# Two attentions and two expert stages on eight cores: the ends of both attentions in another order

### Which function is being tuned?

```python
x = x + attn_a(layernorm(x), ...)   # softmax(q) over features, softmax(k) over tokens,
                                    # context = k^T v, out = q context Wo + bo, then layernorm(xn + out)*gamma + beta
x = x + ffn(layernorm(x), ...)      # logits = x Wr + br, top 2 of 8 experts, gate = softmax of the two logits
                                    # out += gate_e * (((x W1 + b1) * silu(x W2 + b2)) W3 + b3), hidden 2730
x = x + attn_b(layernorm(x), ...)   # causal, 16 half-heads: y1 - lambda*y2, rms-normed rotary q and k, then Wproj
x = x + ffn(layernorm(x), ...)
```

### What does the change do?

In the first attention the variance of a row is taken by one VectorE instruction in place of two ScalarE ones, and scatters of the first two groups are issued for one tile (two scatters) after each row tile from the ninth on. The weights of the second attention are loaded in 12 blocks, each when its ring place is free in the last expert, where before three loads waited for the last hidden matmul. In the second attention the late pieces are set closer, so that they end before the last unit of a query tile; scatters are issued for one tile after a unit; and the ring places 12 to 23 are loaded as heads of the last query tile finish (before, places 12 to 15 after the last scores). The last four tiles have a new order on all engines: output projections are not held up by the routing of the tile before.

```diff
-EARLY = (tuple(range(12)), (0, 1, 2, 3, 4, 5, 12, 13, 14, 15))
+EARLY = (tuple(range(12)), (0, 1, 2, 3, 4, 5) + tuple(range(12, 24)))
...
@@ first attention, GpSimd
-            if t == 10:
-                self.r_scatter(e, 0, 0)
-            elif t == 14:
-                self.r_scatter(e, 0, 1)
-        for g in range(2, NG):
-            self.r_scatter(e, 0, g)
+            if t >= 8:
+                self.r_scatter(e, 0, t - 8)
+        for lc in range(8, NLC):
+            self.r_scatter(e, 0, lc)
...
@@ first attention, ScalarE and VectorE
-        e.wait_ge(s("a_ss"), t + 1)
-        n = a.did(e.activation(self.xvar[b], self.sx[b][:, 0:1], AF.Square))
-        a.after(n)
-        n = a.did(e.activation(self.xvar[b], self.xvar[b], AF.Identity, scale=-1.0, bias=self.sx[b][:, 1:2]))
-        a.after(n)
-        n = a.did(e.activation(self.xrs[b], self.xvar[b], AF.Ln, bias=self.epst[:, 0:1]))
+        e.wait_ge(s("a_nv"), t + 1)
+        n = a.did(e.activation(self.xrs[b], self.xvar[b], AF.Ln, bias=self.epst[:, 0:1], scale=-1.0))
...
         e.bn_aggr(self.zmv[b][:], self.a_bn[:]).then_inc(s("a_var2"), 1)
+        if t >= 1:
+            self.a_vector_nv(e, t - 1)
...
+    def a_vector_nv(self, e, t):
+        s, b = self.s, t % 2
+        e.wait_ge(s("a_ss"), t + 1)
+        if t >= 2:
+            e.wait_ge(s("a_xn2"), t - 1)
+        e.scalar_tensor_tensor(self.xvar[b], self.sx[b][:, 0:1], self.sx[b][:, 0:1], self.sx[b][:, 1:2], ALU.mult,
+                               ALU.subtract).then_inc(s("a_nv"), 1)
...
@@ end of the first expert stage, GpSimd
-            if f == 0 and j == NEXP * UNITS + RING - UNITS + NHK - 1:
-                e.wait_ge(s("f_hmm"), NHK * NEXP)
+            if f == 0 and j == NEXP * UNITS:
                 flag = self.load_flag(g)
                 with e.If_cmp(flag, 0, "IS_EQ"):
-                    self.b_weights(e, "bWk", self.wkT, "pre_wk")
-                    self.b_weights(e, "bWq", self.wqT, "pre_wq")
-                    self.b_weights(e, "bWv", self.wvT, "pre_wv")
+                    for k in range(12):
+                        self.f_free(e, NEXP * UNITS + k)
+                        self.b_early(e, k)
...
@@ second attention, late pieces and GpSimd
-        k, at = (hp * 2 + m_) * (4 * qt + 4) + kt, [5 + p * (n - 6) // 31 for p in range(32)]
+        k, at = (hp * 2 + m_) * (4 * qt + 4) + kt, [5 + p * (n - 20) // 31 for p in range(31)]
...
         for sg, qt, hp, m_, kt in self.b_steps():
-            if kt == 4 * qt + 3:
-                self.b_pool_unit(g, qt, hp, m_)
-            late = self.b_late(qt, hp, m_, kt)
-            if late and late[1] == 10:
-                self.r_scatter(e, 1, qt - 1)
-        e.wait_ge(s("b_smm"), 320)
-        for j in EARLY[1][6:]:
-            self.f_unit(e, 1, j)
-        self.r_scatter(e, 1, 3)
-        self.r_scatter(e, 1, 4)
+            if kt < 4 * qt + 3:
+                continue
+            self.b_pool_unit(g, qt, hp, m_)
+            if qt >= 2 and hp < 2:
+                self.r_scatter(e, 1, (qt - 2) * 4 + hp * 2 + m_)
+            if qt < NLT - 1:
+                continue
+            e.wait_ge(s("b_smm"), sg + 1)
+            for j in (12 + hp, 20 + hp) if m_ == 0 else (16 + hp,):
+                self.f_unit(e, 1, j)
+            if hp == 3:
+                self.r_scatter(e, 1, 8 + 2 * m_)
+                self.r_scatter(e, 1, 9 + 2 * m_)
+        for lc in range(12, NLC):
+            self.r_scatter(e, 1, lc)
...
@@ second attention, last tiles, TensorE
-        for n in range(12, NLC):
-            if n + 1 < NLC:
-                self.b_tensor_turn(e, n + 1)
-            self.b_tensor_out(e, n, 0)
-            self.b_tensor_out(e, n, 1)
-            if n > 12:
-                self.b_tensor_route(e, n - 1)
-        self.b_tensor_route(e, NLC - 1)
+        self.b_tensor_turn(e, 13)
+        self.b_tensor_outs(e, 12)
+        self.b_tensor_turn(e, 14)
+        self.b_tensor_outs(e, 13)
+        self.b_tensor_turn2(e, 12)
+        self.b_tensor_turn(e, 15)
+        self.b_tensor_outs(e, 14)
+        self.b_tensor_logits(e, 12)
+        self.b_tensor_turn2(e, 13)
+        self.b_tensor_outs(e, 15)
+        self.b_tensor_logits(e, 13)
+        self.b_tensor_turn2(e, 14)
+        self.r_place(e, 1, NG - 2, P[2][:, 512:1024])
+        self.b_tensor_logits(e, 14)
+        self.b_tensor_turn2(e, 15)
+        self.b_tensor_logits(e, 15)
         self.r_place(e, 1, NG - 1, P[2][:, 512:1024])
...
@@ the same, VectorE (ScalarE likewise)
+        self.b_vector_row(v, 12)
+        self.b_vector_row(v, 13)
+        self.r_take(v, 1, 12, bank)
+        self.b_vector_row(v, 14)
+        self.r_take(v, 1, 13, bank)
+        self.r_rank(v, 1, NG - 2)
+        self.b_vector_row(v, 15)
+        self.r_take(v, 1, 14, bank)
+        self.r_slot(v, 1, NG - 2, bank)
+        self.r_take(v, 1, 15, bank)
+        self.r_rank(v, 1, NG - 1)
+        self.r_slot(v, 1, NG - 1, bank)
```

More of the change, by code:

```diff
@@ L370, in r_vector, with r_scatter @@
             self.r_slot(v, f, NG - 1, bank)
-    def r_scatter(self, e, f, g):
+    def r_scatter(self, e, f, lc):
         s, r = self.s, self.R[f]
+        g = next(g for g, (lo, hi) in enumerate(GROUPS) if lo <= lc < hi)
         e.wait_ge(s("r_idx"), f * NG + g + 1)
-        if g == 0:
+        if lc == 0:
             e.wait_ge(s("f_slot0"), 16 * (f + 1))
[L377 to L382, removed]
+        for c in range(2):
+            k = c * NLC + lc
+            e.indirect_dma_start(
+                out=self.dt["slots"][:], out_offset=bass.IndirectOffsetOnAxis(ap=r.idx[:, k:k + 1], axis=0),
+                in_=self.rowsrc[:, k * 4:k * 4 + 4], in_offset=None).then_inc(s("f_rows"), 16)
     def a_buffers(self):
@@ L860, in a_vector @@
                 self.a_vector_tile(v, t)
+            elif t == NLC:
+                self.a_vector_nv(e, NLC - 1)
             if t >= 3:
@@ L966, in f_sync, with f_free @@
                             in_=dt["slots"][ex * REG + 512:ex * REG + CAP, :]).then_inc(s(f"f_tab{b}"), 16)
[L968 to L972, removed]
+    def f_free(self, e, g):
+        s = self.s
         if g >= RING:
@@ L980, in f_unit @@
                 e.wait_ge(s("f_ymm"), NST * (n + 1))
+    def f_unit(self, e, f, j):
+        s, dt = self.s, self.dt
+        ex, i = divmod(j, UNITS)
+        g = f * NEXP * UNITS + j
+        self.f_free(e, g)
         src = dt["W12"][ex, i] if i < NHK else dt["W3"][ex, i - NHK]
@@ L1466, in b_reload, with b_weights, b_early @@
                     ).then_inc(self.s(f"b_r{t % 2}"), 16)
-    def b_weights(self, e, name, dest, sem):
-        e.dma_start(out=dest.rearrange("p (c d) -> p c d", c=4),
-                    in_=self.dt[name].rearrange("p (c d) -> p c d", c=4)).then_inc(self.s(sem), 16)
+    def b_weights(self, e, name, dest, sem, c):
+        e.dma_start(out=dest[:, c * 2048:(c + 1) * 2048],
+                    in_=self.dt[name][:, c * 2048:(c + 1) * 2048]).then_inc(self.s(sem), 16)
+    def b_early(self, e, k):
+        name, dest, sem = (("bWk", self.wkT, "pre_wk"), ("bWq", self.wqT, "pre_wq"), ("bWv", self.wvT, "pre_wv"))[k // 4]
+        self.b_weights(e, name, dest, sem, k % 4)
     def b_pool(self, g):
@@ L1486, in b_pool @@
         e.wait_ge(s("b_vmm"), NLC)
-        self.b_weights(e, "bWp", self.wpT, "b_wp")
+        for c in range(4):
+            self.b_weights(e, "bWp", self.wpT, "b_wp", c)
         e.dma_start(out=dt["slots"][:], in_=dt["slot_init"][:]).then_inc(s("f_slot0"), 16)
@@ L1596, in b_tensor_out @@
         if n == 0 and h == 0:
-            e.wait_ge(s("b_wp"), 16)
+            e.wait_ge(s("b_wp"), 64)
         if n < 12 and h == 1:
@@ L1617, in b_tensor @@
             if t == 0:
-                e.wait_ge(s("pre_wk"), 16)
+                e.wait_ge(s("pre_wk"), 64)
             if t >= 1:
@@ L1624, in b_tensor @@
             if t == 0:
-                e.wait_ge(s("pre_wq"), 16)
+                e.wait_ge(s("pre_wq"), 64)
             if t >= 1:
@@ L1634, in b_tensor @@
             if t == 0:
-                e.wait_ge(s("pre_wv"), 16)
+                e.wait_ge(s("pre_wv"), 64)
             if t >= 1:
@@ L1660, in b_tensor, with b_tensor_outs, b_tensor_turn2 @@
         self.b_tensor_turn(e, 12)
-        for n in range(12, NLC):
-            if n + 1 < NLC:
-                self.b_tensor_turn(e, n + 1)
-            self.b_tensor_out(e, n, 0)
-            self.b_tensor_out(e, n, 1)
-            if n > 12:
-                self.b_tensor_route(e, n - 1)
-        self.b_tensor_route(e, NLC - 1)
+        self.b_tensor_turn(e, 13)
[14 more added lines that the diff above has]
+        self.b_tensor_logits(e, 15)
         self.r_place(e, 1, NG - 1, P[2][:, 512:1024])
-    def b_tensor_route(self, e, t):
+    def b_tensor_outs(self, e, n):
+        self.b_tensor_out(e, n, 0)
+        self.b_tensor_out(e, n, 1)
+    def b_tensor_turn2(self, e, t):
         s = self.s
-        if t >= 13 and self.group_end(t - 1) is not None:
```

(23 more changed lines are left out.)

### What did one profiled run look like?

One profiled execution on the slowest core, in us unless ns is written; L12 is line 12 of the kernel. 1 busy time (PEld: TensorE's weight loads), 2 busy tenths in 40 slices (PEclk: granted clock), 3 DMA queues, 4 the chain that ended last, 5 costly groups with the idle time before them and its releaser, 6 DMA issues.

```text
span 3246.7 us, 56477 instructions; the slowest of 8 cores (3209.0 to 3246.7 us)
## 1 busy us (share of the span) xinstructions
PE 2975.6 (92%) x22044; PEld 1912.5 (59%) x22044; DVE 827.2 (25%) x1299; ACT 1044.6 (32%) x1496; POOL 816.7 (25%) x913
## 2 busy tenths in 40 slices
PE   7998649999999999996997788948999999999998
PEld 4543237767668667673444455527676686676774
DVE  6416721101111011012874332331011020110110
ACT  5324622122211221213766566822221221212211
POOL 0002441231222222302555212123211322232220
PEclk9999769999999999998999898978999999999999
DMA  8346659899999999986114111139899999999992
GB/s 184 54 92 142 156 90 173 122 164 153 160 153 155 167 155 158 163 145 126 46 33 99 37 50 34 50 79 168 145 162 159 157 158 163 164 157 159 163 163 35
DMA packets 137725, 413.53 MB, mean 127 GB/s; under 512 B 33664, under 2 KB 34048, under 8 KB 136784
## 3 DMA queue, kind: packets, MB, share of 16 engines
q0 software_dynamic: 101648, 342.48, 64.2%
q1 hardware_dynamic: 35808, 67.32, 7.3%
HBM read 634.29 MB, written 67.83 MB: 216 GB/s over the span
## 4 chain that ended last, share of the span: by engine, by line
PE 80%; DVE 7%; issue 4%; ACT 3%; DMA 3%; another core or an unknown queue 1%; POOL 1%; DVEq 0%; ACTq 0%; SPq 0%; POOLq 0%
PE P L1131 39%; PE P L1100 21%; PE P L1574 4%; PE P L1549 3%; PE P L595 2%; PE P L564 2%; PE P L619 2%; PE P L1605 1%; ACT pbf L1774 1%; DVE pf L1843 1%; DVE pf L1844 1%; PE P L1074 1%; PE P L683 1%; PE P L1555 1%
## 5 line engine op out<-in xcount | busy, mean ns | idle before, releaser
L1131 PE MATMUL P<-pbf 128*128 128x280 bf16 x10752 | 1289.2, 283 | 4.4 <-ACTq L83 3.3
L1131 PEld LDWEIGHTS P<-pbf 128*128 128x128 bf16 x10752 | 1052.4, 98 | 239.9 <-issue 9.1
L1216 DVE SCALAR_TENSOR_TENSOR pf<-P,b_sb,pf 128x560 bf16<-128x560 f32 x352 | 281.8, 800 | 1732.1 <-ACT pf L1193 1726.1
L1100 PE MATMUL P<-pbf,pf 128*128 128x512 bf16 (+1 forms) x3520 | 703.4, 379 | 0.0
L1193 ACT ACTIVATE pf<-P,b_sb 128x560 f32<-128x560 f32 x352 | 255.9, 727 | 1040.4 <-PE P L1131 987.7
L1100 PEld LDWEIGHTS P<-pbf,pf 128*128 128x128 bf16 (+1 forms) x3520 | 302.1, 99 | 385.0 <-issue 49.1
L983 POOL DMA_DIRECT2D pbf<-W x528 | 292.2, 766 | 401.6 <-PE P L1131 360.5
L1774 ACT ACTIVATE pbf<-P 128x1024 bf16<-128x1024 f32 (+1 forms) x320 | 271.4, 900 | 92.8 <-PE P L1555 43.7
L1172 ACT ACTIVATE pf<-P,pf 128x1024 f32<-128x1024 f32 x64 | 71.3, 1115 | 516.7 <-PE P L1100 516.7
L1002 POOL DMA_INDIRECT pbf<-nspill,pf x80 | 76.8, 959 | 508.8 <-DMA pf<-slots 490.9
L1574 PE MATMUL P<-pf,pbf 128*128 128x129 bf16 x2176 | 192.8, 230 | 2.5 <-issue 1.2
(11 more groups left out here) (229 smaller groups left out, 2065.4 us busy)
## 6 DMA issues: line engine op xcount, KB each, us to landing
pbf<-W POOLq DMA_DIRECT2D x496, 512.0 KB, 31.3
pf<-xspill SPq DMA_DIRECT2D x32, 512.0 KB, 4.2
pbf<-x SPq DMA_DIRECT2D x16, 512.0 KB, 5.2
pf<-x SPq DMA_DIRECT2D x16, 512.0 KB, 15.0
pbf<-W POOLq DMA_DIRECT2D x32, 256.0 KB, 30.7
y<-pf SPq DMA_DIRECT2D x16, 512.0 KB, 2.9
xspill<-pf SPq DMA_DIRECT2D x12, 512.0 KB
nspill<-pf SPq DMA_DIRECT2D x16, 256.0 KB
```

The lines of the kernel that those rows point to most:

```text
L1100: m = e.matmul(bank[lo:lo + rows, h * 512:h * 512 + 512], self.hT[0:k, hk * CAP + tt * 128:hk * CAP + tt * 128 + rows], w3[0:k, h * 512:h ...
L1131: m = e.matmul(bank[:, h * 512:h * 512 + CAP // 2], self.ring[slot][:, w * 1024 + dk * 128:w * 1024 + dk * 128 + 128], self.xT[:, dk * CAP ...
L1216: e.scalar_tensor_tensor(self.hT[0:rows, hk * CAP:(hk + 1) * CAP].rearrange("p (h t) -> p h t", h=2), bank[0:rows], self.b12_sb[0:rows, c: ...
```

### What were the times without the change?

| what | before |
|---|---|
| median time | 3247.1 us |
| profiled execution, its own time | 3248.26 us |
| span of its slowest core (core 5) | 3246.7 us |
| spans of the 8 cores | 3209.0 to 3246.7 us |
| PE busy | 2975.6 us, 92% |
| DVE / ACT / POOL busy | 25% / 32% / 25% |
| DMA packets of the software queue | 64.2% of 16 engines |
| chain that ended last | PE 80%, DVE 7%, issue 4%, ACT 3%, DMA 3% |

### What was expected?

The prediction took expert-stage matmuls at full granted clock to fill nearly all the span, so shorter boundaries come off whole. Gains of 14 + 8 + 9 = 31 us gave 3216 us, range 3198 to 3235.

### What happened to the run time?

The kernel needs nearly the same time, 0.39% less.

The change made the kernel 0.4% faster: the ratio of the changed kernel's times to those of before is 0.9961, 95% interval 0.9945 to 0.9978, some 13 us of 3248. The forecast was 31 us. Four of seven timed runs of the changed kernel (3438 to 3540 us), the profiled one among them, fell in executions in which four cores of the chip showed a lower granted clock; their times are left out here, and all rows of after are from cores 4 to 7, which were undisturbed.

The account below looks back on a forecast made before the run.

Parts of the forecast that it names:

- the end of the second attention: Last tiles before the second experts: weight-load queue gone, projections back to back, last slot indices near 2167, 14 us earlier.
- between the experts and it: First experts to second attention: weights loaded block by block land earlier, last scatter falls from 11.8 us, gain about 8.
- the end of the first: First attention: two scatters per tile remove ScalarE's 5.7 us pause for the second group, steps move to VectorE; together about 9.
- a stage boundary made shorter comes off the end whole: Whole kernel: expert stages fill nearly all the span with matmuls at full granted clock, so boundary savings count whole.
- the four projections: End of second attention: four output projections back to back from 2131.7, 5.8 us each, ending near 2155.
- what follows them: End of second attention: last tile's row, transposes, logits, rank and slots need some 12 us more, indices near 2167.
- the last scatter: Into xspill, between first experts and second attention: 4 us taken for a free scatter, against 11.8 us before.
- the step moved to VectorE: First attention: two small ScalarE steps per tile, 0.3 us each, move to VectorE; half counted, 4 us over the tiles.
- The prediction's way to a slower kernel: Loads and scatters in the last query tile delay reloads and stores; VectorE waits too; 3280 us with no other gain.
- VectorE's new wait for ScalarE's sums: First attention, part of the slower case: the wait adds 2 us to each of 16 tiles.

### Why was the prediction wrong?

The forecast was 31 us less: 14 at the end of the second attention, 8 between the experts and it, 9 at the end of the first. The measured gain was some 13 us (ratio 0.9961). On the mean of cores 4 to 7 the three terms gave 20.6 us in place of 31, the attention steps took 11.2 us, and small differences elsewhere gave 3.3 us.

**The main cause: the closer spacing of the late pieces lengthened the attention steps, and no term of the sum was for it.** The step of the prediction that failed is its first, that a stage boundary made shorter comes off the end whole, since the expert stages fill nearly all of the span with matmuls. On core 5 the expert stages were 2051 of 3247 us, and the attention steps, 403 us, were taken as unchanged. The diff also put the row pieces of tiles 0 to 11 closer together among the steps (in the second query tile one came every 1.9 steps, now every 1.4), and that alone cost 22.8 us: with the old spacing put back in the changed kernel, the steps on cores 4 to 7 fell from 413.5 to 390.7 us and the ratio to 0.9914; with the close spacing alone in the kernel before, the steps grew by some 24 us on cores 0 to 3 and the kernel was slower (ratio 1.0063). In the changed kernel the steps grew by only 11.2 us, since the rest of the change shortened them by 11.4 us on these cores, which had no term either.

**How it costs.** ScalarE's piece for a row tile, the 1/std, has a fixed place between two exponentials in its instruction stream, and VectorE's statistics for it come a fixed chain of work later (two adds, statistics, aggregate). With fewer steps between the pieces less of that chain is hidden: ScalarE's wait for the statistics went from 29.3 to 44.3 us over 12 tiles, the exponentials behind it were late, and TensorE waited for them. Where TensorE had stood 3.66 us, its granted clock was 0.50 for the 7 us after it, and two score matmuls took 0.61 us in place of 0.39. Over all steps of core 5, close spacing against old, TensorE waited 8.3 us longer for exponentials and was busy 11.9 us longer with the same matmuls, at a mean granted clock of 0.91 in place of 0.95. With the close spacing kept and only these two ScalarE instructions moved one piece later, the wait was 9.3 us and the steps 375.3 us, 38 us shorter than with the change. Against the kernel before they were 27 us shorter, some 11 of which belong to the rest of the change; on cores 0 to 3, where the rest had no such effect, they were 14.7 us shorter. So this one wait carries the loss. What the closeness of the other pieces costs by itself was not separated.

The Trainium skill, "Trainium Architecture — The Big Picture", section "Inside one NeuronCore", has each engine as an instruction stream of its own that meets the others only through semaphores; the trace agrees, with ScalarE's exponentials held 5.60 us behind an instruction on whose result they did not depend. The Trainium skill, "TensorE: Matmul & The Clock Gate", section "HAM oscillation — how this bites in real kernels", describes a kernel whose matmul bursts begin at the lower clock after each wait for a DMA; the trace agrees, with the 0.50 above, here after a wait for ScalarE.

**The three terms of the sum were about right on the core from which they were read, and too large for the others.** On core 5, the slowest before: the end of the second attention gave 11.6 us where 14 were forecast, in part by luck, since the four projections took 19.3 us where 23 were counted, and what follows them 18.5 us where 12 were; the boundary behind the first experts went from 27.5 to 20.8 us, 6.7 for 8, and the last scatter took 4.3 us where 4 had been assumed; the first attention went from 459.9 to 450.5 us, 9.4 for 9, of which no run shows how much came from the scatters and how much from the step moved to VectorE. As a mean over cores 4 to 7 they are smaller (10.2, 4.2 and 6.2 us), since the other cores had less to lose: on core 0 the scatter behind the first experts had taken 6.1 us before the change, not 11.8. With the old spacing put back, the gain was 28 us. That this is near the forecast of 31 is in part luck, as 11.4 us of it on cores 4 to 7 came from the steps, and not from the three boundaries.

**What was feared did not come.** The prediction's way to a slower kernel was that the twelve weight loads and the scatters inside the last query tile would delay it. Without the loads the steps took 413.0 us on core 5, with them 413.1; and with loads and scatters kept and only the old spacing put back, the steps were no longer than before the change. Nor did VectorE's new wait for ScalarE's sums make the first attention slower as a whole; it got 6.2 us faster.

### What carries over to other kernels?

Work spread among the steps of a pipeline costs what its in-order waits expose, on every engine that has a piece of it: before pieces are moved closer, read for each how long it waits for the piece ahead, since that wait is what the spacing hides. Price every line of a diff that changes where instructions stand, also one that only changes an index formula; here it was the largest term. A small instruction that waits for another engine belongs where its own reader needs it, not as early as possible: moving two such instructions one piece later was worth 38 us here.

### What was not expected of the hardware?

In the kernel before, when GpSimd issued eight scatters in a row inside the steps, ScalarE and VectorE of cores 4 to 7 stood until the run was over or nearly so. The profile names no releaser of this kernel, only "remote". Waits of core 5 in the steps, before:

```profile
DVE pf L1973 <- remote: 18.9, 2, 10.4
...
ACT pbf L1774 <- remote: 8.4, 2, 4.9
```

Cores 0 to 3 had no such wait there, and their steps were some 14 us shorter (387 to 390 against 402 us). With two scatters at a time and the old spacing, the first unit of the third and of the fourth query tile on core 5 (an eighth of a query tile's steps) took 16.3 and 18.5 us, before the change 24.5 and 27.0; together that is more than the 12 us by which the steps of core 5 got shorter. There one such wait of VectorE was left, 6.7 us at the end of the steps, behind a run of four scatters. That the run of scatters is what holds the engines is read from where the waits end; it was not tried by itself, and why four of the cores were spared stays open.

The time from the last matmul to the end was 13.5 us in the changed kernel and 15.8 us when only the twelve weight loads were moved back behind the gather (means of cores 4 to 7), though that end is a thousand microseconds later. The runs do not show why.
